# Sum plane once in three of four steps, statistics order and the means' matmul moved, in a grouped-norm and fire-module kernel

## The edit

Step 0 joins the steps with a single product of the sum plane (`FOUR`), so its upper and lower planes are started afresh and VectorE runs `base` for it. Tile 0 of the 1x1 part goes to the even banks and comes ahead of the first difference plane. VectorE's statistics are reordered; the last `bn_aggr` now follows `base(2)`. `group_means` moves behind `upper_plane(i, 2)` and `group_spread` behind `tile1(i, 6)`. ScalarE's and GpSimd's orders, and that of the loads, follow.

```diff
@@ -48,12 +48,12 @@

     SUM, DIFF, UPPER, LOWER = range(PLANES)

-    FOUR = (1, 2)
+    FOUR = (0, 1, 2)

     E1_TILES = [(0, 0), (1, 0), (0, 1), (1, 1), (2, 0), (3, 0), (2, 1), (3, 1)]

     SUB_OF_E1 = [0, 0, 1, 1, 2, 2, 2, 2]
-    E1_IN_EVEN, E1_IN_ODD = (2, 4), (0,)
+    E1_IN_EVEN = (0, 2, 4)

     SQUEEZE_ORDER = [QUARTERS - 1] + list(range(QUARTERS - 1))

@@ -110,7 +110,7 @@
         sq_banks = [ctx.enter_context(nc.psum_tensor(f"squeeze{t}", [P, 512], F32)) for t in range(2)]

         def e1_banks(j):
-            return even_banks if j in E1_IN_EVEN else odd_banks if j in E1_IN_ODD else shared_banks
+            return even_banks if j in E1_IN_EVEN else shared_banks

         mean_ps = sq_banks[1][:, QC:QC + 2 * KC].rearrange("p (k t) -> p k t", t=2)
         spread_ps = sq_banks[1][:, QC + 2 * KC:QC + 3 * KC]
@@ -238,10 +238,9 @@
                                     load(i + 2, b, g, early)
                             if g == 0:
                                 sp.wait_ge(e1_stored[b][g][c], (i - b) * 8 + 16)
+                                load(i + 2, b, g, c)
                             sp.wait_ge(e3_out, 2 * (i * SUBS + g * MC + c + 1))
                             load(i + 2, b, g, MC + c)
-                            if g == 0:
-                                load(i + 2, b, g, c)

             images_run(sp, period)

@@ -306,9 +305,7 @@
                 banks = e1_banks(j)
                 pe.wait_ge(s_low_done, i * BANDS + g + 1)
                 if banks is even_banks:
-                    pe.wait_ge(even_added, i * SUBS + SUB_OF_E1[j])
-                elif banks is odd_banks:
-                    wait(pe, odd_added, i * SUBS + SUB_OF_E1[j])
+                    wait(pe, even_added, i * SUBS + SUB_OF_E1[j])
                 else:
                     pe.wait_ge(diff_kept, i * SUBS + SUB_OF_E1[j] + 1)
                     wait(pe, e1_relu, i * E1S + j)
@@ -335,8 +332,6 @@

             def lower_rows_sum(i, s):
                 wait(pe, odd_added, i * SUBS + s)
-
-                pe.wait_ge(e1_relu, i * E1S + 1)
                 plane(odd_banks, s // MC, SUM, s % MC, True, False)

             def lower_rows(i, s):
@@ -358,12 +353,12 @@

             def period(m, k, has_next, has_second):
                 i, b = m * PER_LOOP + k, k % 2
+                tile1(i, 0)
                 diff_plane(i, 0)
-                tile1(i, 0)
-                upper_rows(i, 0)
-                lower_rows_sum(i, 0)
+                sum_plane(i, 0)
+                upper_plane(i, 0)
                 tile1(i, 1)
-                lower_rows(i, 0)
+                lower_plane(i, 0)

                 tile1(i, 2)
                 diff_plane(i, 1)
@@ -375,13 +370,13 @@
                 tile1(i, 4)
                 diff_plane(i, 2)
                 sum_plane(i, 2)
-                if has_next:
-                    group_means(i + 1)
                 tile1(i, 5)
                 upper_plane(i, 2)
                 if has_next:
+                    group_means(i + 1)
+                tile1(i, 6)
+                if has_next:
                     group_spread(i + 1)
-                tile1(i, 6)
                 lower_plane(i, 2)
                 tile1(i, 7)

@@ -474,25 +469,25 @@

             def period(m, k, has_next, has_second):
                 i, b = m * PER_LOOP + k, k % 2
+                relu1(i, 0)
                 if k > 0:
                     relu3(m, k - 1, 3, 1)
                 keep_diff(m, k, 0)
-                relu1(i, 0)
                 round_planes(i, 1, 0)
                 round_planes(i, 1, 1)
+                round_rows(i, 1)
                 if k > 0:
                     store3(m, k - 1, 3)
+                relu1(i, 1)
                 relu3(m, k, 0, 0)
-                relu1(i, 1)
-                round_rows(i, 1)

                 relu1(i, 2)
                 relu3(m, k, 0, 1)
                 keep_diff(m, k, 1)
                 store1(i, b, 0, 0)
                 relu1(i, 3)
+                relu3(m, k, 1, 0)
                 store3(m, k, 0)
-                relu3(m, k, 1, 0)

                 relu1(i, 4)
                 relu3(m, k, 1, 1)
@@ -505,22 +500,22 @@
                 store3(m, k, 1)
                 relu1(i, 7)
                 relu3(m, k, 2, 0)
-
-                if has_next:
-                    unload_squeeze(i + 1, 0)
                 relu3(m, k, 2, 1)
                 store1(i, b, 1, 0)
+
+                if has_next:
+                    unload_squeeze(i + 1, 0)
+                store1(i, b, 1, 1)
                 if has_next:
                     unload_squeeze(i + 1, 1)
-                store1(i, b, 1, 1)
                 store3(m, k, 2)
                 if has_next:
                     unload_squeeze(i + 1, 2)
                     round_rows(i + 1, 0)
                     unload_squeeze(i + 1, 3)
+                keep_diff(m, k, 3)
+                if has_next:
                     round_planes(i + 1, 0, 0)
-                keep_diff(m, k, 3)
-                if has_next:
                     round_planes(i + 1, 0, 1)
                 relu3(m, k, 3, 0)
                 if not has_next:
@@ -568,22 +563,22 @@

             def period(m, k, has_next, has_second):
                 i, b = m * PER_LOOP + k, k % 2
+                add1(i, b, 0)
                 if k > 0:
                     finish3(m, k - 1, 3, 1)
-                add1(i, b, 0)
+                s_split_low(i, 1)
+                add1(i, b, 1)
                 finish3(m, k, 0, 0)
-                add1(i, b, 1)
                 finish3(m, k, 0, 1)
-                s_split_low(i, 1)
                 add1(i, b, 2)
+                add1(i, b, 3)
                 finish3(m, k, 1, 0)
-                add1(i, b, 3)
+                add1(i, b, 4)
                 finish3(m, k, 1, 1)
-                add1(i, b, 4)
                 add1(i, b, 5)
                 add1(i, b, 6)
+                add1(i, b, 7)
                 finish3(m, k, 2, 0)
-                add1(i, b, 7)
                 finish3(m, k, 2, 1)
                 if has_next:
                     s_split_low(i + 1, 0)
@@ -609,22 +604,22 @@

         @block.vector
         def _(dve):
-            def statistics(i, b, g, k, wait_old=False):
+            def statistics(i, b, g, k, wait_old=False, halves=range(HALVES)):
                 dve.wait_ge(landed[b][g][k], (i - b) * 8 + 16)
                 if wait_old:
                     wait(dve, channels_done, i * KC)
-                for q in range(2 * g, 2 * g + 2):
-                    for h in range(HALVES):
+                for h in halves:
+                    for q in range(2 * g, 2 * g + 2):
                         dve.bn_stats(pieces[:, k, 2 * q + h, :],
                                      images[b][:, k, h, q * QC:(q + 1) * QC]).then_inc(pieces_done, 1)

-            def channel_statistics(i, chunks):
+            def pieces_wait(i, left):
+
+                dve.wait_ge(pieces_done, (i + 1) * HALVES * QUARTERS * KC - left)
+
+            def channel_statistics(chunks):
                 for k in chunks:
                     dve.bn_aggr(mean_var[:, k, :], pieces[:, k, :, :]).then_inc(channels_done, 1)
-
-            def pieces_wait(i):
-                dve.wait_ge(pieces_done, (i + 1) * HALVES * QUARTERS * KC)
-                wait(dve, mean_done, i)

             def step(i, n, instruction, then_wait=False):
                 instruction.then_inc(norm_step, 1)
@@ -723,43 +718,46 @@

             def period(m, k, has_next, has_second):
                 i, b = m * PER_LOOP + k, k % 2
-                first = k == 0
-                if not first:
+                if k > 0:
                     add_odd(m, k - 1, 3)
                 combine(i, 1, 0)
                 combine(i, 1, 1)
-                if first:
-                    for g, c in ((0, 2), (0, 0), (0, 3), (0, 1), (1, 2)):
-                        statistics(1, 1, g, c)
+                base(m, k, 0)
+                add_even(m, k, 0)
                 low(i, 1, 0)
-                add_even(m, k, 0)
+                add_odd(m, k, 0)
                 low(i, 1, 1)
+                if k == 0:
+                    statistics(1, 1, 1, 2)
+
                 if has_next:
                     statistics(i + 1, 1 - b, 1, 0)
-
-                add_odd(m, k, 0)
-                if has_next:
-                    statistics(i + 1, 1 - b, 1, 1)
                 base(m, k, 1)
                 add_even(m, k, 1)
                 if has_next:
+                    statistics(i + 1, 1 - b, 1, 1)
+                    pieces_wait(i + 1, 2 * HALVES)
+                add_odd(m, k, 1)
+                if has_next:
+                    channel_statistics((0, 1, 2))
                     statistics(i + 1, 1 - b, 1, 3)
-                    pieces_wait(i + 1)
-                add_odd(m, k, 1)
-                if has_next:
-                    channel_statistics(i + 1, range(KC))
+                    pieces_wait(i + 1, 0)
+                base(m, k, 2)
+                if has_next:
```

(31 more changed lines are left out.)

## The computation

```python
def _gn(v, G=32, eps=1e-5):            # group norm, no scale or bias
    ...
def conv_ref(x, squeeze_w, squeeze_b, expand1x1_w, expand1x1_b, expand3x3_w, expand3x3_b):
    s = relu(einsum('oc,nchw->nohw', squeeze_w, x) + squeeze_b)        # 512 -> 64 channels
    e1 = relu(einsum('oc,nchw->nohw', expand1x1_w, s) + expand1x1_b)   # 64 -> 256
    e3 = relu(conv3x3(s, expand3x3_w, pad 1) + expand3x3_b)            # 64 -> 256
    return concatenate([e1, e3], axis=1)
out = x + conv_ref(_gn(x), ...)        # x: (32, 512, 56, 56) float32
```

## Baseline

| what | value |
|---|---|
| median of 3 runs | 1543.3 us (1541.98 to 1543.44) |
| the profiled execution | 1542.65 us, its span 1540.8 us |
| TensorE busy | 1490.6 us, 97% of the span |
| VectorE busy | 1236.4 us, 80% |
| GpSimd busy | 1134.4 us, 74% |
| ScalarE busy | 816.9 us, 53% |
| chain that ended last | 91% on TensorE |
| TensorE busy / VectorE busy, 800 to 850 us | 50.00 us / 40.88 us of 50 |
| DMA share and granted clock, 800 to 850 us | 0.75, 1.00 |
| waits of TensorE, 400 to 1300 us | 1.2 us in all, on VectorE's `wsq` |
| longest waits of TensorE in the start | 23.2 us on the statistics, 5.3 us on `p_low` |

### Profiler output for the unedited kernel

One profiled execution on the slowest core, in us unless ns is written; L12 is line 12 of the kernel. 1 busy time (PEld: TensorE's weight loads), 2 busy tenths in 40 slices (PEclk: granted clock), 3 DMA queues, 4 the chain that ended last, 5 costly groups with the idle time before them and its releaser, 6 DMA issues.

```text
span 1540.8 us, 38179 instructions
## 1 busy us (share of the span) xinstructions
PE 1490.6 (97%) x14592; PEld 1247.9 (81%) x14592; DVE 1236.4 (80%) x2277; ACT 816.9 (53%) x1062; POOL 1134.4 (74%) x589
## 2 busy tenths in 40 slices
PE   2799999999999999999999999999999999999997
PEld 1688889888889888889888889888889887888886
DVE  7787887887888888887887888888888887878852
ACT  1455555555555555555555555555555554555554
POOL 3477787777787777787777887777887776877777
PEclk9899999999999999999999999999999999999999
DMA  9377877778877777877788877778877788777734
GB/s 311 125 280 286 309 271 258 268 278 293 305 266 267 265 281 293 302 266 265 267 283 294 295 257 275 269 288 294 290 263 268 269 293 294 276 251 262 277 141 178
DMA packets 140614, 415.07 MB, mean 269 GB/s; under 512 B 8592, under 2 KB 8976, under 8 KB 140432
## 3 DMA queue, kind: packets, MB, share of 16 engines
q1 hardware_dynamic: 70800, 207.05, 40.1%
q10 hardware_dynamic: 69632, 205.54, 34.8%
HBM read 207.03 MB, written 205.52 MB: 268 GB/s over the span
## 4 chain that ended last, share of the span: by engine, by line
PE 91%; POOL 2%; DVE 2%; DMA 2%; issue 1%; SPq 1%; ACT 1%; POOLq 0%; ACTq 0%; DVEq 0%
PE odd L298 26%; PE squeeze L264 21%; PE even L298 19%; PE shared L298 13%; PE shared L319 6%; PE even L319 2%; PE odd L319 1%; PE squeeze L282 1%; POOL stage L567 1%; DMA image<-expand_w_dram 1%; DVE pieces L618 1%; POOL image L559 1%; DMA image<-x_dram 1%; PE squeeze L272 1%; PE squeeze L276 1%
## 5 line engine op out<-in xcount | busy, mean ns | idle before, releaser
L567 POOL TENSOR_TENSOR stage<-stage,image 128x784 f32<-128x784 f32 x256 | 515.6, 2014 | 287.9 <-ACT stage L461 287.9
L618 DVE BATCH_NORM_STATS2 pieces<-image 128x6 f32<-128x392 f32 x1024 | 497.0, 552 | 26.6 <-DMA image<-x_dram 26.0
L559 POOL TENSOR_TENSOR image<-e_kept,image 128x784 f32<-128x784 f32 x256 | 501.6, 1974 | 7.2 <-ACT e_kept L453 7.2
L461 ACT ACTIVATE stage<-stage,e_bias 128x784 f32<-128x784 f32 x256 | 243.2, 951 | 218.2 <-DVE stage L713 142.0
L264 PE MATMUL squeeze<-image,wsq 128*64 128x392 f32 x2048 | 345.3, 495 | 1.2 <-ACT rows L426 1.2
L264 PEld LDWEIGHTS squeeze<-image,wsq 128*64 128x64 f32 x2048 | 144.8, 138 | 180.8 <-issue 178.9
L298 PE MATMUL odd<-p_high,w_high 64*128 64x398 f32 x1536 | 269.9, 346 | 0.0
L298 PE MATMUL odd<-p_low,w_high 64*128 64x398 f32 x1536 | 266.3, 341 | 0.0
L298 PE MATMUL odd<-p_high,w_low 64*128 64x398 f32 x1536 | 265.9, 341 | 0.0
L453 ACT ACTIVATE e_kept<-shared,e_bias 128x784 f32<-128x784 f32 x160 | 146.6, 916 | 193.6 <-PE shared L319 166.5
L683 DVE TENSOR_TENSOR p_low<-planes,p_high 128x784 fp32r<-128x784 f32 x128 | 155.1, 1212 | 59.7 <-ACT p_high L433 58.3
(11 more groups left out here) (76 smaller groups left out, 2118.5 us busy)
## 6 DMA issues: line engine op xcount, KB each, us to landing
image<-x_dram SPq DMA_DIRECT2D x256, 784.0 KB, 7.5
out_dram<-image ACTq DMA_DIRECT2D x128, 784.0 KB, 5.7
out_dram<-stage ACTq DMA_DIRECT2D x128, 784.0 KB, 4.8
image<-expand_w_dram SPq DMA_DIRECT2D x2, 576.0 KB, 11.6
wsq_raw<-squeeze_w_dram SPq DMA_DIRECT2D x1, 128.0 KB, 12.8
image<-expand_w_dram SPq DMA_DIRECT2D x2, 64.0 KB, 12.1
averager<-group_mean_dram SPq DMA_DIRECT2D x1, 64.0 KB, 9.8
sq_bias_raw<-squeeze_b_dram SPq DMA_DIRECT2D x2, 0.2 KB, 9.5
```

The source lines that it names most:

```text
L461: act.activation(rows_of, rows_of, ACT.Relu, bias=e_bias[:, chunk:chunk + 1]).then_inc(e3_relu, 1)
L559: pool.tensor_tensor(res, e1_kept[j % 2][:, :, :], res, ALU.add).then_inc(e1_out, 1)
L567: pool.tensor_tensor(rows_of, rows_of, x_rows, ALU.add).then_inc(e3_out, 1)
L618: dve.bn_stats(pieces[:, k, 2 * q + h, :], images[b][:, k, h, q * QC:(q + 1) * QC]).then_inc(pieces_done, 1)
```

## Forecast, written ahead of the run

TensorE was taken to set the time; stalls waiting on VectorE would give back nearly the whole 52 us plane, leaving 4 us from the loop and some 3 from the start: 1536, called 1534 us, range 1505 to 1555.

## Timing with the edit

The edit cost 3.0% of the run time.

The changed kernel takes 1588.0 us (1583.6 to 1593.0 in four runs) against 1542.6 us: a ratio of 1.030, 95% interval 1.026 to 1.033. It is slower by 45 us, outside the range that was forecast.

The account below looks back on a forecast made before the run.

Parts of the forecast that it names:

- The saved plane: On TensorE, one plane of nine matmul pairs fewer per image: 1.62 us each, 52 us for 32, if TensorE stays fed.
- The added `base` pair: On VectorE, two `base` pairs more ahead of the last aggregation, step 0's and step 2's, about 1.8 us a pair.
- the 18.1 us of VectorE's work: VectorE's work from odd sum to aggregation's end before the change: 19.6 us less 1.5 idle; with two pairs, 21.7 us.
- The other side named: Aggregation 0.5 us later still, for instance by longer low parts: images lose more than the plane gave, about 1553 us; slower: 0.29.
- The waits of TensorE: TensorE, at the means' matmul after 21.1 us, stalls some 1.5 us there or at `lower_plane(1)`, as VectorE needs 22.6 us.
- 0.3 us at the spread: Between means and spread TensorE has one tile left against about 1.2 us of matmul and small operations: 0.3 us more lost.
- the 0.1 us gained: The loop's period per image, 46.28 us before, was to become 0.1 us shorter, 4 us in all.
- some 3 us off at the start: At the kernel's start, four statistics leave the first period, saving some 3 us.

## Review

### Why the prediction was wrong

**The main cause.** The new orders start VectorE's subtraction of the upper and lower planes, and its low parts (the rounding rests of the planes), while GpSimd is in the middle of an addition. Such a VectorE operation, with two operands in SBUF, then takes up to 2.7 us instead of 0.97 us, and TensorE waits for what VectorE makes next. With five GpSimd operations at the start of the period cut to a small part of their columns, the changed kernel took 1521.0 us; with five others, later in the period, cut in the same way it took 1595.7 us; unedited, 1588.0 us. So the overlap at that place is worth about 67 us, more than the plane that the change saves. It came with the orders: with the sum plane multiplied twice in step 0 and no `base` there, as in the original, but all the new orders kept, the kernel took 1583.6 us, some 40 us more than the original.

**The saved plane: right.** It was put at 1.62 us an image, 52 us. With the overlap out of the way, an ordinary period was 45.5 us with the plane saved and 47.1 us with the plane multiplied twice, 1.6 us apart. The times, 1521.0 and 1563.9 us, are only 43 us apart, because both kernels have a few longer periods of their own, told below, and those of the kernel that saves the plane add up to more.

**The added `base` pair: right as a cost, wrong as the cause by itself.** It was put at 1.8 us and two instructions of 0.96 us show it. But leaving it out, with the sum plane multiplied twice and all else as changed, gave 1583.6 us, 4 us less. Taking the statistics of two of the eight chunks short, 79 us of VectorE's busy time, gave 1593.9 us in its one run. There 11 of 30 periods did shorten to between 45.4 and 45.7 us, although the subtraction was caught in them; in 16 others a difference of rows was caught as well, and TensorE stood still for some 3 us. So VectorE's load and the overlap act together: the load leaves little slack, and the caught operations use it up. Adding up VectorE's work alone was the wrong account, since each operation's length depended on what GpSimd was doing when it started.

**The step that failed.** The prediction carried the 18.1 us of VectorE's work over from the trace of before, added the two pairs and let step 0's `base` wait only for its sum plane; longer operations beside GpSimd it put at nothing. From the odd sum to the last aggregation it expected 22.6 us; the trace shows 24.0 us. The subtraction alone took 2.68 us instead of 0.96 us and kept `base` from starting for 4.4 us after the odd sum had begun, where the forecast's own terms give 3.8 us; the first low part took 1.88 us instead of 1.28 us. The diff had the reason in it: GpSimd now takes `add1(0)` first, which its input lets start 0.23 us ahead of the subtraction, where before it began with `finish3`, released 0.04 us behind it.

**The other side named, priced too low.** "Longer low parts" by 0.5 us an image and 1553 us was the right kind of event. The size was off: the subtraction lost 1.7 us in 28 of the 32 images. The 22 ordinary periods of 47.0 to 47.5 us cost 23 us over 46.3 us each; five in which the difference of the rows ahead of it was caught too took 49.9 to 51.6 us and cost 22 us. Of these 22 us an estimated 9 are TensorE's clock: after a standstill of 2.7 to 3.1 us the granted clock was at half for 3.5 us in each of the five, which the prediction did not have. Three more, at every sixth image, where the program's loop returns, took 49.1 to 49.3 us and cost 9 us; TensorE stands still there for 1.4 us each time with nothing that the profile shows to wait for ("issue"). They go with the single product of the sum plane: the kernels that have it show them, with the overlap and without, and those that multiply it twice do not. Why was not tried. These three sums come to 54 us, more than the 45 us measured, because the original kernel has three longer periods too, 4 us in all, and the start and the end of the changed one are some 3 us shorter.

**The waits of TensorE: places right, sum too small.** They were expected at the means or `lower_plane(1)`, 1.5 us, and 0.3 us at the spread. The ordinary period has 0.4, 1.0 and 0.5 to 0.6 us at step 0's `base`, step 1's `base` and the means. The forecast's sum was also not its own terms' sum: 1.5 and 0.3 us are more than the 1.62 us of the plane, so the period should have come out 0.2 us longer and the time near 1546 us; the 0.1 us gained and the 1534 us leave the 0.3 us out. Putting the means back ahead of step 2's `base` left the time at 1588.5 us, so their place was not the cause; yet the new order from step 1's odd sum to the means holds a wait of its own. With the overlap removed and the sum plane multiplied twice, that wait of 0.5 to 0.6 us is nearly the only one left, the period is 47.1 us against 46.3 us before, and the time 21 us above that of the original kernel. One period of 53.8 us near the end, in which TensorE waited 3.7 us for the squeeze's weights, is in those 21 us too, with some 6 us. That the order ahead of the means makes most of the rest is read from that trace; no run took it away alone.

So the account, from run to run, is: 1543 us, plus 21 for the orders without the overlap, minus 43 for the single product (minus 1.6 us a period, plus its own longer periods), plus 67 for the overlap, is 1588 us. The forecast had minus 52 for the plane, plus 48 for waits that it put down to VectorE's added work, and some 3 us off at the start. (The overlap's 67 us hold for the single product; with the plane multiplied twice, VectorE has slack and removing the overlap gave 20 us, 1583.6 to 1563.9 us.)

**Which operations are hit, and by how much.** The Trainium skill, in "SBUF — State Buffer" under "SBUF: two separate sides" and "Who interferes with whom", says that VectorE and GpSimd share one pair of SBUF ports, that a VectorE instruction with two SBUF inputs contends with a GpSimd instruction that reads SBUF, and that whichever starts first has the pair for its whole length. The traces agree on who is hit: the subtraction took 2.67 us with both operands in SBUF, while `base` (one operand in PSUM, 0.95 to 0.98 us) and `bn_stats` (0.51 to 0.57 us) kept their length whenever GpSimd was running. They agree on the length too. In the changed kernel's trace there are 118 row combinations, subtractions and low parts that started with 0.15 us or more of a GpSimd operation left, and every one took its uncaught length plus what that operation had left, less 0.12 to 0.14 us: 2.68 us with 1.85 us left, 1.88 us with 1.04 us left, 1.06 us with 0.22 us left. The subtraction lost the same 1.7 us each time because GpSimd had 1.8 us left each time.

### What to carry to other kernels

Before reordering two engines, list the VectorE operations with both operands in SBUF and see in the trace which GpSimd operation is running when each starts, and how much of it is left; here that overlap cost more than a matmul plane. An average of "busy" hides this: look for the same operation with two lengths. Look at the periods one by one as well, since one run's average can hide short periods and long ones side by side. And when a saving does not show, shorten the suspect where it overlaps and, as a control, equally many of the same engine's operations where it does not.

### What the runs showed of the hardware

- The collision is decided by hundredths of a microsecond. The subtraction 0.04 us ahead of the GpSimd add took 0.96 us and the add 2.66 us; the low part 0.09 us behind `s_split_low` took 2.64 us and `s_split_low` its usual 1.90 us.
- A caught operation of 0.97 us took up to 2.68 us and one of 0.56 us up to 2.27 us: 1.7 us more in both cases, with 1.8 us of the GpSimd operation left. The low parts, caught too, varied between 0.97 and 2.67 us, with what was left.
- Between 90 and 1500 us of the changed kernel's trace, TensorE's granted clock was at half (1.2 GHz) for 3.5 us after each of the five standstills of 2.7 to 3.1 us, and stayed at full speed after those of 0.2 to 1.5 us.
- Less work on VectorE can cost time: with 79 us less of it, in one run, the difference of rows ahead of the subtraction was caught 16 times instead of 5.
